# Attention scores in fp32 on four 32-row strips of TensorE, in place of bf16 score products over stacked 128-row operands

### What is the reference?

```python
# x: (4, 256, 256) fp32; 16 heads of 16 channels; 8 experts of 176, top 2, and one shared
def attention(x, Wq, bq, Wk, bk, Wv, bv, Wo, bo):
    B, S, E = x.shape
    H, D = 16, E // 16
    q = (x @ Wq + bq).reshape(B, S, H, D)
    k = (x @ Wk + bk).reshape(B, S, H, D)
    v = (x @ Wv + bv).reshape(B, S, H, D)
    q = apply_rope(q, cos, sin)          # pairs (even, odd) of channels are rotated
    k = apply_rope(k, cos, sin)
    scores = einsum('bshd,bthd->bhst', q, k) / sqrt(D)
    scores = where(causal, -inf, scores)
    attn = softmax(scores, axis=-1)
    out = einsum('bhst,bthd->bshd', attn, v).reshape(B, S, E)
    return out @ Wo + bo

xn = layernorm(x)
return x + attention(xn, ...) + experts(xn, ...)   # gate: sqrt(softplus), top 2 of 8; SwiGLU
```

### What does the change do?

The weight columns of q and k are reordered on ScalarE, so that the projection comes out with channels on the partitions, 256 tokens at a time, even and odd channels in separate banks. VectorE adds the bias and multiplies by cosine and sine in one operation each; GpSimd adds the pairs. The result goes to a scratch tensor in DRAM and comes back in fp32 with each head's 16 channels on its own strip of 32 partitions. All score products are then fp32 products of 16 rows (maxima) or 17 rows (the 17th is the row maximum against -1, brought there by a DMA of 4 rows a unit), one head a strip and a PSUM bank. A half of a unit interleaves two strips of maximum products with the other two strips of score products. The products with v are cut into 128 columns each and copied out by ScalarE unit by unit, through a ring of three. The bf16 parts, the stacks and their transposes are gone. Removed blocks are left out here; they are in the listing of the kernel before.

```diff
-SLOTS = 8
-TOPS = 6
-STACK = SLOTS * HD
+STACK = HD + 1
-AHEAD = 3
+AHEAD = 4
+RING = 3
+TOPS = 4
...
-        q_st = sb("q_st", [P, HEADS, TOKENS], BF16)
-        k_st = sb("k_st", [P, HEADS, TOKENS], BF16)
+        qk = sb("qk", [P, 2, BATCH, GROUPS, SEQ])
...
+        xt, with_cos, with_sin, turned = [], [], [], []
+        for r in range(2):
+            taken[0] = r * WORK // 2
+            xt.append(carve(2 * SEQ).rearrange("p (k t) -> p k t", k=KT2))
+            with_cos.append(carve(4 * SEQ).rearrange("p (m e t) -> p m e t", m=2, e=2))
+            with_sin.append(carve(4 * SEQ).rearrange("p (m e t) -> p m e t", m=2, e=2))
+            turned.append(carve(4 * SEQ).rearrange("p (m e t) -> p m e t", m=2, e=2))
+            assert taken[0] <= (r + 1) * WORK // 2
+        tables = with_cos[1].rearrange("p m e t -> p (m e t)")[:, 0:4 * P].rearrange("p (n s c) -> p n s c", n=2, s=2)
+        w_turned = att[:, :, 0:P].rearrange("p (k m e) c -> p k m e c", k=KT2, m=2)
+        scratch = nc.dram_tensor("scratch", (BATCH, 2, 2 * P, SEQ), F32)
...
+            sp.wait_ge(minus_set, 1)
+            sp.dma_start(qk[HD:P:STRIP, 1, :, :, :].rearrange("p b g t -> p (b g) t"),
+                         minus[:, :].unsqueeze(1).to_broadcast([GH, BATCH * GROUPS, SEQ])).then_inc(minus_in, 16)
+            for b in range(BATCH):
+                for e in range(2):
+                    sp.wait_ge(roped, 2 * b + e + 1)
+                    sp.dma_start(scratch[b].rearrange("m (e p) t -> p e m t", e=2)[:, e],
+                                 turned[b % 2][:, :, e, :]).then_inc(turned_out[e], 16)
+                for e in range(2):
+                    sp.wait_ge(turned_out[e], 16 * (b + 1))
+                for i in range(GH):
+                    for m in range(2):
+                        sp.dma_start(qk[STRIP * i:STRIP * i + HD, m, b, :, :],
+                                     scratch[b, m].rearrange("(d g i) t -> i d g t", g=GROUPS, i=GH)[i]).then_inc(stack_in[b], 16)
+                if b == 0:
+                    sp.dma_start(b_o[:, :], bo.partition_broadcast(P)).then_inc(late_in, 16)
+                    sp.dma_start(b_g[:, :], gate_b.partition_broadcast(P)).then_inc(late_in, 16)
+                    sp.dma_start(tie_s[:, :], tie.partition_broadcast(P)).then_inc(late_in, 16)
+                    sp.dma_start(w_o[:, :, :], wo.rearrange("(k p) n -> p k n", p=P)).then_inc(late_in, 16)
+                    sp.dma_start(w_13[:, :, :, :], w13).then_inc(experts_in, 16)
+                    sp.dma_start(w_2[:, :, :], w2).then_inc(experts_in, 16)
+                    sp.dma_start(pick[:, :], rows_of).then_inc(experts_in, 16)
+            for u in range(UNITS_A):
+                b, g = divmod(u, GROUPS)
+                sp.wait_ge(topt_done, u + 1)
+                sp.dma_start(qk[HD:P:STRIP, 0, b, g, :], top_c[:, u % TOPS, :]).then_inc(tops_in[u % TOPS], 16)
...
+            def rope(b):
+                pool.wait_ge(even_done, b + 1)
+                pool.wait_ge(odd_done, b + 1)
+                if b >= 2:
+                    for e in range(2):
+                        pool.wait_ge(turned_out[e], 16 * (b - 1))
+                c, s, to = with_cos[b % 2], with_sin[b % 2], turned[b % 2]
+                pool.tensor_tensor(to[:, :, 0, :], c[:, :, 0, :], s[:, :, 1, :], ALU.subtract).then_inc(roped, 1)
+                pool.tensor_tensor(to[:, :, 1, :], c[:, :, 1, :], s[:, :, 0, :], ALU.add).then_inc(roped, 1)
...
+            def select(u, half):
+                pool.wait_ge(exp_done, 2 * u + half + 1)
+                i = 2 * (1 - half)
+                w = p_t[:, u % RING, i:i + 2, :].rearrange("p i (n t) -> p (i n) t", n=2)[:, :, 0:P]
+                pool.affine_select(out=w, in_=w, compare_op=ALU.is_ge, fill=0.0, base=0,
+                                   pattern=[[0, 4], [1, P]], channel_multiplier=-1).then_inc(sel_done, 1)
...
             def top_turned(u):
-                b, g = divmod(u, GROUPS)
-                rows = slice(TOPS * HD, (TOPS + 1) * HD)
                 act.wait_ge(topt_ready, u + 1)
-                act.activation(q_st[rows, g * GH:(g + 1) * GH, b * SEQ:(b + 1) * SEQ],
-                               ps[rows, 0, :].bitcast(BF16)[:, 2 * SPARE:2 * SPARE + SEQ].unsqueeze(1).to_broadcast([HD, GH, SEQ]),
+                if u >= TOPS:
+                    act.wait_ge(tops_in[u % TOPS], 16 * (u // TOPS))
+                act.activation(top_c[:, u % TOPS, :].rearrange("p (s t) -> p s t", s=2), ps[0:GH, 6:8, SPARE:],
                                ACT.Copy).then_inc(topt_done, 1)
...
+            def softmax(u, half):
+                act.wait_ge(s2_ready, 2 * u + half + 1)
+                if u >= RING:
+                    act.wait_ge(pv_ready, u - RING + 1)
+                i = 2 * (1 - half)
+                act.activation(p_t[:, u % RING, i:i + 2, 0:SPARE], ps[:, 4 + i:6 + i, 0:SPARE],
                                ACT.Exp, scale=HD ** -0.5).then_inc(exp_done, 1)
...
+            def o_out(u, src):
+                act.wait_ge(pv_ready, u + 1)
+                if u >= RING:
+                    act.wait_ge(o_ready, u - RING + 1)
+                act.activation(o_c[:, u % RING, :].rearrange("p (s t) -> p s t", s=2), src, ACT.Copy).then_inc(o_out_done, 1)
...
+            def turn(b, e):
+                dve.wait_ge(odd_ready if e else even_ready, b + 1)
+                if b >= 2:
+                    dve.wait_ge(roped, 2 * (b - 1))
+                for m in range(2):
+                    raw = ps[:, 2 + 2 * (b % 2) + e, m * SEQ:(m + 1) * SEQ]
+                    bias = b_qk[:, 2 * m + e:2 * m + e + 1]
+                    dve.scalar_tensor_tensor(with_cos[b % 2][:, m, e, :], raw, bias, cos_t[:, :], ALU.add, ALU.mult)
+                    last = dve.scalar_tensor_tensor(with_sin[b % 2][:, m, e, :], raw, bias, sin_t[:, :], ALU.add, ALU.mult)
+                last.then_inc(odd_done if e else even_done, 1)
+            def values(b):
+                dve.wait_ge(vg_ready, b + 1)
+                dve.tensor_tensor(v_pad[:, 2 * b:2 * b + 2, :, 0:HD], ps[:, 6:8, 0:DIM].rearrange("p s (h d) -> p s h d", h=HEADS),
+                                  b_v.rearrange("p (h d) -> p h d", h=HEADS).unsqueeze(1).to_broadcast([P, 2, HEADS, HD]),
+                                  ALU.add).then_inc(v_done, 1)
+                dve.tensor_copy(z[:, 2 * b:2 * b + 2, :], ps[:, 6:8, DIM:DIM + EXPERTS]).then_inc(z_done, 1)
+            def row_max(u, half):
+                b, g = divmod(u, GROUPS)
+                dve.wait_ge(s1_ready, 2 * u + half + 1)
+                h = slice(g * GH + 2 * half, g * GH + 2 * half + 2)
+                dve.tensor_reduce(top[:, 2 * b, h], ps[:, 2 * half:2 * half + 2, 0:P], AX.X, ALU.max)
+                dve.tensor_reduce(top[:, 2 * b + 1, h], ps[:, 2 * half:2 * half + 2, P:SPARE], AX.X, ALU.max).then_inc(max_done, 1)
...
+            def attended(u, o):
+                b, g = divmod(u, GROUPS)
+                dve.wait_ge(o_ready, u + 1)
+                step(dve.reciprocal(rsum[:, u % 2, :, :].unsqueeze(3), o[:, :, :, HD:HD + 1]))
+                dve.tensor_tensor(att[:, 2 * b:2 * b + 2, g * GH * HD:(g + 1) * GH * HD].rearrange("p s (h d) -> p s h d", d=HD),
+                                  o[:, :, :, 0:HD], rsum[:, u % 2, :, :].unsqueeze(3).to_broadcast([P, 2, GH, HD]),
+                                  ALU.mult).then_inc(att_done, 1)
...
+            def queries_keys(b):
+                pe.wait_ge(xt_done, b + 1)
+                if b == 0:
+                    pe.wait_ge(w_turned_set, 4)
+                for e, ready, used in ((0, even_ready, even_done), (1, odd_ready, odd_done)):
+                    if b >= 2:
+                        pe.wait_ge(used, b - 1)
+                    elif b == 1:
+                        pe.wait_ge(tables_set, 2)
+                    for m in range(2):
+                        for k in range(KT2):
+                            mm = pe.matmul(ps[:, 2 + 2 * (b % 2) + e, m * SEQ:(m + 1) * SEQ], w_turned[:, k, m, e, :],
+                                           xt[b % 2][:, k, :], start=(k == 0), stop=(k == KT2 - 1))
+                    mm.then_inc(ready, 1)
+            def values_gate(b):
+                if b >= 1:
+                    pe.wait_ge(v_done, b)
+                    pe.wait_ge(z_done, b)
+                for s in range(2):
+                    for k in range(KT2):
+                        mm = pe.matmul(ps[:, 6 + s, 0:QKVG - 2 * DIM], xt[b % 2][:, k, s * P:(s + 1) * P], w_qkvg[:, k, 2 * DIM:],
+                                       start=(k == 0), stop=(k == KT2 - 1))
+                mm.then_inc(vg_ready, 1)
...
+            def masks(half):
+                for i in (2 * half, 2 * half + 1):
+                    pe.matmul(ps[:, i, :].rearrange("p (c t) -> p c t", t=P)[:, 0:3:2, :], id_b[:, :],
+                              mask[:, :].unsqueeze(1).to_broadcast([P, 2, P]), start=True, stop=False, skip_group_check=True)
```

(185 more changed lines are left out.)

598 lines of the change are left out of this document (146 added, 452 removed).

### What does the profiler show before the change?

The page is one execution under the profiler, slowest core; times in us unless marked ns, Lnnn a source line. Parts: engine busy times, 40 slices in busy tenths (PEclk is TensorE's granted clock), DMA queues, the critical chain, the costliest instruction groups (busy, mean ns, idle before and its releaser), DMA issues. The chain is left out here.

```text
span 227.5 us, 4213 instructions
## 1 busy us (share of the span) xinstructions
PE 193.7 (85%) x1532; PEld 120.5 (53%) x1532; DVE 174.3 (77%) x334; ACT 122.2 (54%) x201; POOL 115.9 (51%) x197
## 2 busy tenths in 40 slices
PE   8398397777396878979899888999999999999992
PEld 3145185444393656657676745565554457554460
DVE  0897999999999687997957977846666684666762
ACT  2047557554476796986868977713333330333330
POOL 8117775555766267666664484524333342433341
PEclk9979979999978899999999999999999999999998
DMA  4892000000000000000000000000000002000002
GB/s 157 292 399 95 1 0 3 1 0 4 0 3 0 0 0 3 4 0 3 0 3 3 1 0 3 1 1 3 0 0 0 3 0 92 0 0 3 0 1 92
DMA packets 4200, 6.67 MB, mean 29 GB/s; under 512 B 1081, under 2 KB 3641, under 8 KB 4052
## 3 DMA queue, kind: packets, MB, share of 16 engines
q1 hardware_dynamic: 3748, 5.98, 7.1%
q10 hardware_dynamic: 432, 0.43, 0.6%
HBM read 5.36 MB, written 1.05 MB: 28 GB/s over the span
## 5 line engine op out<-in xcount | busy, mean ns | idle before, releaser
L382 POOL TENSOR_TENSOR work<-work 128x512 f16<-128x512 f32 (+1 forms) x26 | 30.1, 1158 | 53.5 <-ACT work L526 53.5
L535 ACT ACTIVATE work<-ps 128x512 f32<-128x512 f32 (+1 forms) x26 | 15.5, 595 | 48.2 <-PE ps L1033 48.2
L1033 PE MATMUL ps<-xh,w 128*128 128x512 f16 (+1 forms) x104 | 39.5, 380 | 0.0
L1033 PE MATMUL ps<-xl,w 128*128 128x512 f16 (+1 forms) x104 | 39.4, 379 | 0.0
L626 DVE TENSOR_REDUCE top<-ps 128x2 f32<-128x512 f32 (+1 forms) x48 | 31.6, 686 | 8.6 <-PE ps L906 8.3
L816 DVE SCALAR_TENSOR_TENSOR work<-work,ps 128x512 f32<-128x512 f32 (+1 forms) x26 | 17.8, 686 | 20.3 <-ACT work L535 20.3
L478 ACT ACTIVATE work<-ps 128x768 f32<-128x768 f32 x32 | 25.9, 812 | 10.5 <-PE ps L973 10.2
L350 POOL TENSOR_SCALAR_AFFINE_SELECT work<-work 128x512 f32<-128x512 f32 x32 | 19.7, 640 | 17.5 <-ACT work L478 17.5
L1071 PE MATMUL ps<-w,work 128*128 128x256 bf16 (+1 forms) x208 | 27.0, 273 | 0.4 <-POOL work L382 0.4
L849 PE MATMUL ps<-w_qkvg,work 128*128 128x512 f32 (+1 forms) x64 | 25.9, 539 | 0.9 <-ACT work L414 0.9
L1071 PEld LDWEIGHTS ps<-w,work 128*128 128x128 f16 (+1 forms) x208 | 18.4, 97 | 7.8 <-issue 4.8
(11 more groups left out here) (146 smaller groups left out, 353.9 us busy)
## 6 DMA issues: line engine op xcount, KB each, us to landing
w<-in_w SPq DMA_DIRECT2D x1, 1584.0 KB
out<-att SPq DMA_DIRECT2D x4, 256.0 KB, 2.3
w<-in_w SPq DMA_DIRECT2D x1, 832.0 KB
w_qkvg<-in_wqkvg SPq DMA_DIRECT2D x1, 776.0 KB, 8.3
xin<-in_x SPq DMA_DIRECT2D x1, 768.0 KB, 6.9
b_qkv<-in_bqkv ACTq DMA_DIRECT2D x1, 384.0 KB, 4.3
xin<-in_x SPq DMA_DIRECT2D x1, 256.0 KB, 5.2
w_o<-in_wo SPq DMA_DIRECT2D x1, 256.0 KB, 7.7
```

What stands on the lines that cost most here:

```text
L382: pool.tensor_tensor(hp[0:r, 1, v % 4, :], h32[0:r, v % 4, :], hp[0:r, 0, v % 4, :], ALU.subtract).then_inc(hl_done, 1)
L1033: mm = pe.matmul(ps[0:r, k0 + n, :], w_13[:, n, k, j * P:j * P + r], part[:, k, t0:t0 + HALF], start=(k == 0 and m == 0), stop=(k == KT2 - ...
```

### What were the times without the change?

| what | value |
|---|---|
| time, median of 3 runs | 229.18 us (228.97 to 229.47) |
| span of the profiled execution | 227.5 us |
| TensorE matmul (PE) busy | 193.7 us (85%) |
| TensorE weight loads (PEld) busy | 120.5 us (53%) |
| VectorE (DVE) busy | 174.3 us (77%) |
| ScalarE (ACT) busy | 122.2 us (54%) |
| GpSimd (POOL) busy | 115.9 us (51%) |
| first load of the scores that feed the exponentials | 78.04 us |
| last load of those scores | 130.8 us |

### What was expected?

First stage bound by TensorE's fp32 products, then VectorE's maxima; second by TensorE's unit, VectorE and ScalarE below it. Sum: 229 - 28 (earlier scores) + 16 (longer units) = 217 us, range 203 to 235.

### What happened to the run time?

Slower: a run takes 29.2% more time than it did.

The changed kernel takes 298.76 us (median of 4; 294.42 to 301.9) where the kernel before takes 229.12 us (228.97 to 229.47): 1.292 times as long, with a 95% interval of 1.285 to 1.299. The profiled execution spans 295.6 us.

The account below looks back on a forecast made before the run.

Parts of the forecast that it names:

- Start of the row maxima's products at 41 us: First stage, stacks gone: TensorE's fp32 products take some 6 us a sequence, 25 from about 13 us; maxima start near 41.
- Scores from 50 us on: End of first stage: four units of maxima ahead, VectorE-bound at about 2.3 us, let scores start near 50 us, gaining 28.
- A unit of 4.4 us: Second stage, 16 units: score products 2.6 us plus the rest make about 4.4 us a unit, 70 in all, 16 more.
- The rest of a unit: Second stage, beside score products: 0.9 us for v, 0.45 masks, 0.5 transposes, little more for changes of shape.
- The strongest way to the other side: Second stage: strips' loads and products hardly overlap, a unit takes 6 us or more, 96 in all, time 243 us.

### Why was the prediction wrong?

The prediction was 217 us (203 to 235) and faster; the kernel took 298.76 us, 1.29 times the time before. The main cause is the clock that TensorE was granted: it stood at 1.00 through the attention of the kernel before and at 0.50 through that of the changed kernel, whose stage of scores and exponentials took 126 us instead of 54, where 70 were forecast. The prediction had four steps. In them a unit is the work for four heads of one sequence, done in two halves, and each head's products use one strip of 32 of TensorE's 128 rows.

**Start of the row maxima's products at 41 us: right, 3 us early.** With the stacks of bf16 parts gone they start at 38.1 us. TensorE's projections from 20 to 38 us are busy 16.98 of 18 us at full clock, one sequence in 5.7 us, where 6 were forecast.

**Scores from 50 us on: wrong by 21 us.** The prediction called the round trip of q and k through DRAM hidden but for the first sequence. The data was; the order of issue was not read. The sync engine issues the transfer of the first maxima behind the stacking of all four sequences (until 67 us), and TensorE stood 14.3 us for it. With ScalarE issuing these transfers instead, the scores start at 56.6 us instead of 70.9, and the kernel takes 285.6 us, about 12 us less. The four units of maxima ahead of the scores took 17 us instead of 9, 8 us more, against which stand the 3 us of the early start; the remaining 1.5 us are the masks and transposes between the wait and the scores. The clock is most of those 8 us: the first two halves, still at full clock, took 1.2 us each, the later ones at half clock 2.1 us.

**A unit of 4.4 us: wrong, 8.8 us, and this is the step that failed and the main cause.** The sum took every duration from rows at full clock (1.00 in the attention of the kernel before) and asked only whether strips overlap. They overlap better than assumed: at full clock the 16 records of a half, on four strips, take 0.94 us, where 1.3 was forecast; on 128 rows, one after another, they took 2.8 us. But TensorE's granted clock fell from 1.00 to 0.50, from 2.4 to 1.2 GHz, within 3 us of the first products on 16-row strips, and stayed there for 160 us until full-array products of the experts began. The runs show that the few rows at work made it fall here, not gaps or the number of products. The engine was busy without a break from 41 to 55 us (14.00 of 14.00 us) at 0.50. With the strips contracting 32 rows, the added ones zeros, and nothing else changed in attention, the clock is 1.00 while four strips are at work, a unit takes 5.55 us and the kernel 265.57 us. With two full-array bf16 products added to each bank ahead of every half it is 0.98 to 1.00, and the kernel takes 274.03 us, 23 us less for more work. With all score products over 128 rows, one after another, it is 1.00 as well, and the kernel takes 300.66 us. The Trainium skill, page "TensorE: Matmul & The Clock Gate", section "What's actually happening", says that the gate goes by how busy the engine has recently been. By the profile's busy time this trace differs, as the clock was at 0.50 with the engine busy 14.00 of 14.00 us on narrow strips, and the measurement decides.

**The rest of a unit: short by 1.9 us.** At full clock a unit still took 5.55 us where 4.4 was forecast, although its strips took 1.9 us instead of 2.6. The sum had no wait in it, and the trace has one of 1.3 us in 14 of the 16 units: ScalarE copies the products with v only behind its second exponential, and TensorE's next unit begins with their transposes. Masks and transposes took 0.6 and 0.8 us a unit, where the sum had 0.45 and 0.5. With the transposes of these products moved back by one more unit, at full clock, early units took 3.98 us.

The strongest way to the other side was named as strips that hardly overlap, at 243 us. Side and stage were right, the mechanism was not: they overlap, at half the clock.

In numbers: of the 67 us lost (1.292 against 1), 12 go with the issue of the maxima's transfers by another engine (1.239), and 43 more when the strips also have 32 rows and full-array products fill in where only two strips work (1.053, 241.45 us, clock 1.00 through attention). That kernel has its first scores at 58.7 us, 19 us earlier than the kernel before where 28 were forecast, and its attention from there takes 82 us where 70 were forecast, so even at full clock, with the added products in it, it stays behind the kernel before. Of the 12 us left, 11 went in one execution and 5 to 7 in three others when the transposes were moved back by one unit as well (230.33 and 234.67 to 236.68 us). What remains is not settled.

On overlap the Trainium skill's page "TensorEngine Tiling (Array Packing)", section "Key Properties", states that different tiles can load weights and multiply in parallel. The trace with 32-row strips agrees: 16 weight loads of 128 fp32 columns and their products fit in 0.94 us, where four such loads on the full array took 0.42 us.

### What carries over to other kernels?

Durations read from rows at 2.4 GHz hold for a new kind of product only if that product keeps the clock. Before products on few rows replace full ones over a long stretch, price the stretch at half clock too, and try padding the strips to their 32 rows and keeping all four at work; here zeros were enough and took TensorE no longer (0.92 us for eight records on 16 rows as on 32, at full clock). When a new transfer feeds the critical engine, read the issuing queue's program from its top: what stands ahead of the first one counts, not its own latency.

### What did the runs show of the hardware?

- Four strips of 16 or 17 rows: granted clock 0.50. The same with full-array bf16 products among them: 0.98 to 1.00. Four strips of 32 rows, about half of them zeros: 1.00. Two strips of 32 rows: 0.50 (0.51 over a stretch in which the engine was busy 16.00 of 16.00 us). Two strips of 32 rows with full-array bf16 products among them: 1.00. These are runs of one kernel; what lies between them wasn't tried.
- A half's 16 fp32 records on four strips side by side take 0.94 us, weight loads included, where the same records on all 128 rows took 2.8 us, both at full clock.
- Padded strips keep the clock less safely than that sounds. With a wait of 1.3 us in nearly every unit it stayed at 1.00. In the kernel with the transposes moved back it fell to 0.50 right behind a wait of TensorE of 2.6 us, was back at 1.00 by 94 us, and fell again behind a wait of 1.6 us.
